# Attention and graph layer over 16 batches: clears, folded vectors and weight loads placed elsewhere in the prologue

## What was changed

The loads of W1, Wo, a1, a2, bv and bo move from before the pipeline to behind the first k stack in the same queue; the first load of `adj` moves ahead of that of Wv. The clears of the two extra rows of both k stacks and the making of the spread vectors become `clear_rows`, in VectorE's order after the masks of batch 0 and before the low part of the third projection. `fold` moves to between row scores 11 and 12 of batch 0, `take_fold` to behind maximum 19 of batch 0, and the two small copies of the output bias into `bias_rows` move to behind the second stack of maxima of batch 0. `mask_graph` gets one more wait, from batch 3 on.

```diff
+            def load_rest():
+                weight(g_p[:, 3, :], W1, d_wrest)
+                sp.dma_start(wo[:], Wo.rearrange("(c p) o -> p c o", p=P)).then_inc(d_wrest, 16)
+                sp.dma_start(ab_col[:, 0, :], a1).then_inc(d_wrest, 16)
+                sp.dma_start(ab_col[:, 1, :], a2).then_inc(d_wrest, 16)
+                for c in range(FT):
+                    sp.dma_start(ab_col[:, 2, c:c + 1], bv[c * P:(c + 1) * P].rearrange("(p a) -> p a", a=1)).then_inc(d_wrest, 16)
+                sp.dma_start(bo_row, bo.rearrange("(a d) -> a d", a=1)).then_inc(d_wrest, 16)
...
                 if b == 0 and i == 1:
+                    load_rest()
                     load_next(1)
-                if b == 0 and i == 3:
-                    sp.wait_ge(c_zero, 1)
-                    sp.wait_ge(c_bias, 3)
-                    for r, part in ((0, b_high), (1, b_low)):
-                        sp.dma_start(bias_rows[r:r + 1, 0, :].bitcast(F32), part.bitcast(F32)).then_inc(d_rows, 16)
...   in stack_max
+                if b == 0 and g == 1:
+                    sp.wait_ge(c_zero, 1)
+                    sp.wait_ge(c_bias, 3)
+                    for r, part in ((0, b_high), (1, b_low)):
+                        sp.dma_start(bias_rows[r:r + 1, 0, :].bitcast(F32), part.bitcast(F32)).then_inc(d_rows, 16)
...
+            sp.dma_start(adj_in[:], adj[0].rearrange("(t p) m -> p t m", p=P)).then_inc(d_adj, 16)
             weight(g_p[:, 2, :], Wv, d_wv)
-            weight(g_p[:, 3, :], W1, d_wrest)
-            sp.dma_start(wo[:], Wo.rearrange("(c p) o -> p c o", p=P)).then_inc(d_wrest, 16)
...
-            sp.dma_start(adj_in[:], adj[0].rearrange("(t p) m -> p t m", p=P)).then_inc(d_adj, 16)
...   in mask_graph
+                if b > 2:
+                    dve.wait_ge(gmax_done, (b - 2) * NT)
...
-            def take_fold():
+            def clear_rows():
                 dve.memset(k_st[0][3 * HD:KR, :, :].bitcast(F32), -1.0)
                 dve.memset(k_st[1][3 * HD:KR, :, :].bitcast(F32), -1.0)
+                dve.wait_ge(d_wrest, 112)
+                dve.wait_ge(c_pool, 1)
+                for k in range(3):
+                    for c in range(FT):
+                        n = FT * k + c
+                        dve.tensor_scalar(spread[:, n * P:(n + 1) * P], ones[:], ab_col[:, k, c:c + 1], None,
+                                          ALU.mult).then_inc(c_spread, 1)
+
+            def take_fold():
                 dve.wait_ge(c_fold, 1)
...   VectorE, before the pipeline
-            dve.wait_ge(d_wrest, 112)
-            dve.wait_ge(c_pool, 1)
-            for k in range(3):
-                for c in range(FT):
...   VectorE, the pipeline
-                maximum(s, 19); mask_rows(s + 1); maximum(s, 20); turn_back(s - 1, 0); maximum(s, 21)
+                maximum(s, 19); mask_rows(s + 1)
+                if s == 0:
+                    take_fold()
+                maximum(s, 20); turn_back(s - 1, 0); maximum(s, 21); add_mask(s - 1, 7, 3); maximum(s, 22)
...
-                mask_graph(s + 1); maximum(s, 30); low_part(s + 1, 2); moments2(s - 3, 1); maximum(s, 31)
-                residual(s - 1, 0)
                 if s == -1:
-                    take_fold()
-                maximum(s + 1, 0); moments1(s - 1, 0); add_mask(s, 2, 3)
+                    clear_rows()
+                low_part(s + 1, 2); moments2(s - 3, 1); maximum(s, 31); residual(s - 1, 0); maximum(s + 1, 0)
+                moments1(s - 1, 0); add_mask(s, 2, 3)
...   TensorE, the pipeline
-                row_scores(s, 11); weigh(s - 1, 3); denominators(s - 1, 0); row_scores(s, 12)
+                row_scores(s, 11); weigh(s - 1, 3); denominators(s - 1, 0)
+                if s == 0:
+                    fold()
+                row_scores(s, 12); scores(s - 1, 5, 1); spread_f2(s - 2); row_scores(s, 13); scores(s - 1, 5, 2)
...
                 scores(s, 2, 2); project_out(s - 1, 0, 1)
-                if s == -1:
-                    fold()
                 row_scores(s + 1, 0); scores(s, 2, 3); project_out(s - 1, 1, 0); weigh(s, 1)
```

More of the change, by code:

```diff
@@ L201, in _, with weight @@
         def _(sp):
+            def weight(place, src, done):
+                sp.dma_start(place.rearrange("p (c o) -> p c o", c=FT),
+                             src.rearrange("(c p) o -> p c o", p=P)).then_inc(done, 16)
+            def load_rest():
[6 more added lines that the diff above has]
+                sp.dma_start(bo_row, bo.rearrange("(a d) -> a d", a=1)).then_inc(d_wrest, 16)
             def load_xT(b):
@@ L273, in store @@
                 sp.dma_start(out[b].rearrange("(t p) d -> p t d", p=P), h1[:]).then_inc(d_out, 16)
-            def weight(place, src, done):
-                sp.dma_start(place.rearrange("p (c o) -> p c o", c=FT),
-                             src.rearrange("(c p) o -> p c o", p=P)).then_inc(done, 16)
             sp.dma_start(xT_in[:], xT[0].rearrange("(c p) n -> p c n", p=P)).then_inc(d_xT, 16)
@@ L283, in _ @@
             sp.dma_start(bk_col[:], bk).then_inc(d_wqk, 16)
+            sp.dma_start(adj_in[:], adj[0].rearrange("(t p) m -> p t m", p=P)).then_inc(d_adj, 16)
             weight(g_p[:, 2, :], Wv, d_wv)
-            weight(g_p[:, 3, :], W1, d_wrest)
-            sp.dma_start(wo[:], Wo.rearrange("(c p) o -> p c o", p=P)).then_inc(d_wrest, 16)
-            sp.dma_start(ab_col[:, 0, :], a1).then_inc(d_wrest, 16)
-            sp.dma_start(ab_col[:, 1, :], a2).then_inc(d_wrest, 16)
-            for c in range(FT):
-                sp.dma_start(ab_col[:, 2, c:c + 1], bv[c * P:(c + 1) * P].rearrange("(p a) -> p a", a=1)).then_inc(d_wrest, 16)
-            sp.dma_start(bo_row, bo.rearrange("(a d) -> a d", a=1)).then_inc(d_wrest, 16)
-            sp.dma_start(adj_in[:], adj[0].rearrange("(t p) m -> p t m", p=P)).then_inc(d_adj, 16)
             for s in range(FIRST, LAST):
@@ L772, in _ @@
                 maximum(s, 17); low_part(s + 1, 0); invert(s - 1, 0); maximum(s, 18); add_mask(s - 1, 6, 3)
-                maximum(s, 19); mask_rows(s + 1); maximum(s, 20); turn_back(s - 1, 0); maximum(s, 21)
[L774 to L777, removed]
-                mask_graph(s + 1); maximum(s, 30); low_part(s + 1, 2); moments2(s - 3, 1); maximum(s, 31)
-                residual(s - 1, 0)
+                maximum(s, 19); mask_rows(s + 1)
+                if s == 0:
+                    take_fold()
+                maximum(s, 20); turn_back(s - 1, 0); maximum(s, 21); add_mask(s - 1, 7, 3); maximum(s, 22)
+                low_part(s + 1, 1); maximum(s, 23); moments2(s - 3, 0); maximum(s, 24); add_mask(s, 0, 3)
+                maximum(s, 25); maximum(s, 26); normalise(s - 1, 0); elu_low(s - 3, 1); maximum(s, 27)
+                elu(s - 3, 1); maximum(s, 28); turn_sums(s - 1, 1); invert(s - 1, 1); turn_back(s - 1, 1)
+                add_mask(s, 1, 3); maximum(s, 29); normalise(s - 1, 1); mask_graph(s + 1); maximum(s, 30)
                 if s == -1:
-                    take_fold()
-                maximum(s + 1, 0); moments1(s - 1, 0); add_mask(s, 2, 3)
+                    clear_rows()
+                low_part(s + 1, 2); moments2(s - 3, 1); maximum(s, 31); residual(s - 1, 0); maximum(s + 1, 0)
+                moments1(s - 1, 0); add_mask(s, 2, 3)
         @block.tensor
@@ L962, in _ @@
                 scores(s - 1, 4, 3); graph_sum(s - 3, 0, 1); row_scores(s, 10); scores(s - 1, 5, 0)
-                row_scores(s, 11); weigh(s - 1, 3); denominators(s - 1, 0); row_scores(s, 12)
[L964 to L968, removed]
+                row_scores(s, 11); weigh(s - 1, 3); denominators(s - 1, 0)
+                if s == 0:
+                    fold()
+                row_scores(s, 12); scores(s - 1, 5, 1); spread_f2(s - 2); row_scores(s, 13); scores(s - 1, 5, 2)
+                row_scores(s, 14); scores(s - 1, 5, 3); graph_sum(s - 3, 1, 0); weigh(s - 1, 4)
+                row_scores(s, 15); graph_sum(s - 3, 1, 1); scores(s - 1, 6, 0); project(s + 1, 0, 0)
+                row_scores(s, 16); project(s + 1, 0, 1); scores(s - 1, 6, 1); row_scores(s, 17); turn_max(s, 0)
+                row_scores(s, 18); scores(s - 1, 6, 2); weigh(s - 1, 5); scores(s - 1, 6, 3); row_scores(s, 19)
                 project(s + 1, 1, 0); scores(s - 1, 7, 0); project(s + 1, 1, 1); row_scores(s, 20)
@@ L977, in _ @@
                 project(s + 1, 2, 1); row_scores(s, 31); scores(s, 2, 1); project_out(s - 1, 0, 0)
-                scores(s, 2, 2); project_out(s - 1, 0, 1)
-                if s == -1:
-                    fold()
[L981 to L984, removed]
+                scores(s, 2, 2); project_out(s - 1, 0, 1); row_scores(s + 1, 0); scores(s, 2, 3)
+                project_out(s - 1, 1, 0); weigh(s, 1); row_scores(s + 1, 1); project_out(s - 1, 1, 1)
+                row_scores(s + 1, 2); turn_max(s, 1); scores(s, 3, 0); row_scores(s + 1, 3); scores(s, 3, 1)
+                project(s + 1, 3, 0); scores(s, 3, 2); row_scores(s + 1, 4); scores(s, 3, 3)
```

## What the kernel has to compute

```
def _L0_gnn_ref(inputs, adj, Wq, bq, Wk, bk, Wv, bv, Wo, bo):
    q = (inputs @ Wq + bq).reshape(bs, n, N_HEADS, HEAD_DIM)
    k = (inputs @ Wk + bk).reshape(bs, n, N_HEADS, HEAD_DIM)
    v = (inputs @ Wv + bv).reshape(bs, n, N_HEADS, HEAD_DIM)
    logits = jnp.einsum('bqhd,bkhd->bhqk', q, k) / np.sqrt(HEAD_DIM)
    logits = jnp.where((adj > 0)[:, None, :, :], logits, NEG_INF)
    attn = jax.nn.softmax(logits, axis=-1)
    out = jnp.einsum('bhqk,bkhd->bqhd', attn, v).reshape(bs, n, EMBED_DIM)
    return jax.nn.relu(out @ Wo + bo)

def _L1_gnn_ref(graph_input, adj, W, a1, a2):
    h = jnp.einsum('bnf,of->bno', graph_input, W)
    e = jax.nn.leaky_relu(h @ a1 + jnp.swapaxes(h @ a2, 1, 2), negative_slope=ALPHA)
    attn = jax.nn.softmax(jnp.where(adj == 0, NEG_INF, e), axis=2)
    return jax.nn.elu(jnp.einsum('bnm,bmf->bnf', attn, graph_input))

x = _layernorm(x + _L0_gnn_ref(x, adj, ...), axis=-1)
x = _layernorm(x + _L1_gnn_ref(x, adj, ...), axis=-1)
```

## The kernel as it stood

| what | value |
|---|---|
| time, median of 3 runs | 961.98 us (959.82 to 962.3) |
| the profiled execution: time, span | 959.76 us, 958.0 us |
| PE busy | 889.6 us, 93% |
| DVE busy | 842.7 us, 88% |
| ACT busy | 610.7 us, 64% |
| POOL busy | 624.4 us, 65% |

### One profiled run, no edit

How to read it: one execution, slowest core, us unless ns; L and a number is a source line. 1 busy time by engine, 2 the same in 40 slices (tenths; PEclk the granted TensorE clock), 3 DMA queues, 4 the chain that set the end, 5 groups by cost and what they waited for, 6 DMA issues and landing times. The chain is left out here.

```text
span 958.0 us, 16570 instructions
## 1 busy us (share of the span) xinstructions
PE 889.6 (93%) x4716; PEld 563.7 (59%) x4716; DVE 842.7 (88%) x2183; ACT 610.7 (64%) x1201; POOL 624.4 (65%) x568
## 2 busy tenths in 40 slices
PE   4388999999999999999999999999999999999754
PEld 3254555766666665766666665766666665745343
DVE  4687898999998999999999999999999999988752
ACT  1035557576767767576767767576767767576754
POOL 1026867777685867877685867877685867868611
PEclk9589999999999999999999999999999999999997
DMA  7578775656576675556576685655576674611001
GB/s 170 114 147 134 152 149 98 120 100 132 121 146 133 114 171 92 139 106 134 119 146 133 112 172 93 140 107 131 121 145 134 113 169 74 139 18 46 14 31 44
DMA packets 68684, 111.97 MB, mean 117 GB/s; under 512 B 5617, under 2 KB 23282, under 8 KB 68594
## 3 DMA queue, kind: packets, MB, share of 16 engines
q1 hardware_dynamic: 68594, 110.91, 58.0%
HBM read 51.65 MB, written 8.39 MB: 63 GB/s over the span
## 5 line engine op out<-in xcount | busy, mean ns | idle before, releaser
L439 ACT ACTIVATE probs<-score_bank 128x512 f32<-128x512 f32 x512 | 298.2, 598 | 160.1 <-PE score_bank L866 82.6
L590 DVE CUSTOM_DVE_ANT_0 a_bank<-a_bank,mask_a 128x512 f32<-128x512 f32 x512 | 353.2, 692 | 37.4 <-PE a_bank L840 34.8
L321 POOL TENSOR_TENSOR psums<-psums,probs 128x512 f32<-128x512 f32 x256 | 341.5, 1361 | 5.1 <-ACT probs L439 5.1
L317 POOL TENSOR_TENSOR psums<-probs 128x512 f32<-128x512 f32 x128 | 188.9, 1502 | 164.0 <-PE m_bank L892 148.4
L866 PE MATMUL score_bank<-q_st,k_st 98*128 98x512 f32 x512 | 278.2, 545 | 2.2 <-ACT probs L439 2.1
L840 PE MATMUL a_bank<-k_st,q_st 96*128 96x512 f32 x512 | 227.1, 445 | 26.7 <-DVE maxes L590 17.4
L840 PEld LDWEIGHTS a_bank<-k_st,q_st 96*128 96x128 f32 x512 | 98.4, 192 | 108.8 <-DVE maxes L590 63.8
L865 PE MATMUL score_bank<-mask_t,ident_bf 128*128 128x512 bf16 x384 | 149.0, 388 | 2.9 <-ACT probs L439 2.6
L882 PE MATMUL o_bank<-probs,v 128*32 128x512 f32 x1024 | 136.9, 607 | 0.7 <-ACT probs L439 0.7
L940 PE MATMUL m_bank<-rows,g_pT 128*128 128x256 f32 x512 | 122.0, 383 | 0.8 <-ACT g_pT L489 0.8
L866 PEld LDWEIGHTS score_bank<-q_st,k_st 98*128 98x128 f32 x512 | 100.6, 196 | 31.2 <-issue 11.7
(11 more groups left out here) (98 smaller groups left out, 1388.5 us busy)
## 6 DMA issues: line engine op xcount, KB each, us to landing
adj_in<-in_adj SPq DMA_DIRECT2D x16, 1024.0 KB, 8.5
q_st<-q_h SPq DMA_DIRECT2D x64, 256.0 KB, 7.1
k_st<-k_h SPq DMA_DIRECT2D x64, 256.0 KB, 5.6
adj_in<-in_adjT SPq DMA_DIRECT2D x16, 1024.0 KB, 5.2
xT_in<-in_xT SPq DMA_DIRECT2D x16, 512.0 KB, 7.7
q_st<-q_l SPq DMA_DIRECT2D x32, 256.0 KB, 6.7
k_st<-k_l SPq DMA_DIRECT2D x32, 256.0 KB, 7.0
rows<-in_x SPq DMA_DIRECT2D x16, 512.0 KB, 3.9
```

Of the source, the lines that this page charges most:

```text
L317: pool.tensor_tensor(psums[:, j, :], probs[(u - 1) % 2][:, j, :], probs[u % 2][:, j, :], ALU.add).then_inc(add_done, 1)
L321: pool.tensor_tensor(psums[:, j, :], psums[:, j, :], probs[u % 2][:, j, :], ALU.add).then_inc(add_done, 1)
L439: act.activation(probs[u % 2][:, j, :], score_bank[c % 2][:], ACT.Exp, scale=SCALE).then_inc(exp_done, 1)
L590: dve.tensor_tensor_reduce(a_bank[n % 2][:], a_bank[n % 2][:], mask_a[b % 2][:, t, :], 1.0, -3.0e38, ALU.add, ALU.max, maxes[:, t, h:h + 1 ...
```

## Timing with the edit

The edit saved 0.72% of the run time.

| | before | after |
|---|---|---|
| median (range) of 20 runs | 963.44 us (959.32 to 965.75) | 954.37 us (952.25 to 963.71) |
| profiled execution: time, span | 959.76 us, 958.0 us | 953.26 us, 951.5 us |

The ratio after to before is 0.9928, 95% interval 0.9907 to 0.9949: about 6.9 us less, as the means have it (963.1 and 956.2 us). The medians lie 9.1 us apart. Single executions of one kernel spread over 6.4 us before and 11.5 after, where five of twenty took 960 to 964 us, so neither the means nor the spans of two profiles need differ as the medians do.

A forecast was written before the change was run, and what follows sets the result against it. VectorE was taken to set the pace in the pipeline's filling. A first maximum 7 us earlier, less 3 us for fold and take-over, gave -4 us: 957.9 us, 8 times in 10 between 953.8 and 961.8.

The forecast's parts named there:

- VectorE sets the pace in the filling: Filling of the pipeline: later stages hang on the row maxima; an earlier first maximum moves the rest forward as a whole.
- The first maximum comes 5 to 9 us earlier, 7 taken: Batch 0: clears leave the stretch before the first maximum, late loads cost 0.6 to 4.3 us; 7 us gained.
- the bounds of 28.6 to 32.3: Before the first maximum: the late weight loads land between 28.6 and 32.3, at 3.7 us from issue to landing.
- the stretch that went: VectorE before the first maximum: two clears and the take-over, from 30.93 to 40.39, 9.5 us.
- The fold on TensorE, 2.9 us, and the take-over: Fold between row scores 11 and 12, take-over after maximum 19: 4.6 us if all counts, 3 taken.
- The way to the other side: Slower case: loads late, only 4 us gained, fold 5.8 us at half clock, take-over 1.7 on path; 965.5 us; slower 0.10.

## Review

### Why the prediction was right, and where a term was off

The forecast was 957.9 us, 953.8 to 961.8, most likely faster; 954.37 us was measured, a ratio of 0.9928 (0.9907 to 0.9949). Direction and mechanism were right. **The main cause is the place of the two clears of the k stacks.** Moved alone in the kernel before, they took it to 955.52 us, a ratio of 0.9923 (0.9908 to 0.9937); put back alone in the changed kernel, they took the whole gain away (963.51 us, ratio 1.0017, 0.9995 to 1.0038). They had held VectorE for 8.6 us between the landing of the first k stack and the first row maximum; now they run while that stack is in transfer.

- *VectorE sets the pace in the filling, and an earlier first maximum moves the rest forward as a whole.* Right for this change. Every profile shows 53.9 us a batch from batch 4 on, so a lead at the end of the filling is kept: 6.54 us at the mask of batch 15, 6.5 in the span. With the loads early again and a wait that keeps a mask and GpSimd's adds apart, the first maximum came another 2.6 us earlier, the span was another 3.1 us shorter, and the time 950.93 us. But inside the filling a lead can be lost: in the profile with the clears moved alone it was 8.6 us at the first maximum and 4.5 early in batch 1, behind a wait of 4.23 us for a k stack and a stretch at a clock of 0.62.
- *The first maximum comes 5 to 9 us earlier, 7 taken.* 7.7 us, from 40.39 to 32.68. The late loads (W1, Wo and the vectors) landed in time for the spread vectors to start at 30.84, within the bounds of 28.6 to 32.3. They cost some 2.5 us: with the loads early the first maximum stood at 30.15, 10.2 us earlier than before. So the stretch that went was 10.2 us and not 9.5; the prediction counted it from the row of the first clear, and left out the 0.9 us ahead of that row.
- *The fold on TensorE, 2.9 us, and the take-over, VectorE's 1.7 us of copying its results out, come back on the path, 3 of the 4.6 in all.* This term was wrong: of the lead of 7.7, only 0.1 us was missing at maximum 31 of batch 0. They did delay, the fold by 2.2 us and the take-over by 1.7, and both were paid back behind. In the kernel before TensorE ran at half clock there, with row scores that waited for the maxima (granted clock 0.51 at maxima 12 to 17, which took 6.4 us). With the fold in that place the clock stays at 1.00, and the same maxima take 4.0. Three other profiles with the fold before the first row score show 6.0 to 6.3 us, and three more with it between the row scores 4.0; the changed kernel with fold and take-over alone put back is one of the slow ones (6.0). The take-over falls into the transfer of the stacks of batch 1: the wait for its k stack was 2.67 us before and 1.02 after. That stack is issued behind the take-over, but into a queue that is busy with transfers issued ahead of it, so the delay came out of the wait.
- *What the sum left out.* The two small copies of the output bias moved too, in front of the second stacks of batch 1 in the one load queue. Row score 16 of batch 1 then waited for its q stack, and 1.06 us of the lead was lost. This is read from the traces and not tried alone. Three other profiles with the copies in that place lose 1.0 us at the same maximum, and those with them in the old place lose nothing; where the queue had a microsecond to spare (the changed kernel with the fold put back) only 0.1 us was lost.
- *The way to the other side* (late loads, the fold at half clock, 965.5) did not come: the fold took 2.75 us from its first matmul to its last, at a granted clock of 1.00. Put back before the first row score, with the loads still late, it did run slow (4.7 us, clock 0.60), and the gain shrank to 1.6 us (ratio 0.9983, 0.9967 to 0.9999): late loads go with a late fold.

So the sum in the profiles is -7.7 at the first maximum, +0.1 for fold and take-over, +1.06 for the bias copies: -6.5, where -4 was forecast. The baseline was off as well: 961.98 us over three runs, 963.44 over twenty. A second profile of the unchanged kernel (962.60 us) shows where: behind the same wait for the k stack the clock fell to 0.72 in a 6 us window that the first profile has at 1.00, which cost 1.6 us; another 1.4 went while the pipeline emptied. That the measured median lies inside the range, by 0.6 us, is in part luck: laid around 963.44 us, the same sum gives 959.4 us, with 955.3 to 963.3.

On the clears' price the Trainium skill ("VectorE: DVE Perf Modes", section "Zero memsets can be issued as uint32 (trn2)") says that a memset takes one cycle per element, whatever the type. The trace fits a price per element: 4096 elements of a partition take 4.28 us from start to start, 1.04 ns each. No run here varies their number or their type.

### What to carry to other kernels

In the prologue of a long pipeline, look at what the first step of the pacing engine waits for, and move its set-up work into a transfer it has to wait out anyway; here that was worth the whole gain. Before charging moved work at full price, look at what follows: a sparse stretch in which TensorE falls to half clock, or a wait on a queue that is busy anyway, can give it back, as both did here. And in a single load queue a small copy that moves can delay whatever now stands behind it; here two copies cost 1.06 us.

### What the runs showed of the hardware

- The row mask (VectorE, int32 to bf16, 2048 elements a partition) took 1.22 us with GpSimd idle, 2.19 beside its adds in the changed kernel, and 7.17 in one profile of the changed kernel with the clears put back: it started 0.1 us behind an add, and GpSimd ran that add and four more with no gap, 1.24 us from start to start; the mask ended 1.1 us behind the last of them. That execution took 970.9 us, where the median of that kernel is 963.5. The adds of the changed kernel follow each other as closely, but there the mask came in between two of them, and the add behind took 2.26 us. The Trainium skill ("SBUF — State Buffer", section "Who interferes with whom") says that VectorE and GpSimd share one pair of ports as an exclusive lock, that a VectorE instruction in a two-port mode takes part in it, and that the loser blocks for the whole instruction. The trace agrees with blocking, but not with its end: the mask waited out five adds, four of which began behind it. What decides between the two cases is not shown. That the upper times of the changed kernel (960 to 964 us, five of twenty) come from the same is not shown either: none of them was profiled.
- The granted clock after a wait is not the same in each execution of one kernel: 1.00 or 0.72 behind waits of 2.67 and 2.74 us.
- With the clears alone the k stack of batch 1 was issued 2.45 us earlier than in the changed kernel (57.48 against 59.93), but what waited for it started 0.9 us later (70.18 against 69.26). The next load of 1 MB was issued 4.1 us ahead of that start there, and 0.9 us ahead of it in the changed kernel; whether that is the reason was not tried.
